# One place in SBUF for the keys of phase 2, with reordered instruction lists

**Trace summary.** One profiled execution on the slowest core, in us unless ns is written; L12 is line 12 of the kernel. 1 busy time (PEld: TensorE's weight loads), 2 busy tenths in 40 slices (PEclk: granted clock), 3 DMA queues, 4 the chain that ended last, 5 costly groups with the idle time before them and its releaser, 6 DMA issues.

```text
span 1127.6 us, 20323 instructions
## 1 busy us (share of the span) xinstructions
PE 1038.7 (92%) x5664; PEld 862.4 (76%) x5664; DVE 853.2 (76%) x1470; ACT 726.8 (64%) x2138; POOL 745.3 (66%) x630
## 2 busy tenths in 40 slices
PE   4378999998999998999988999999999999999997
PEld 2256877787877777778867888888888888888886
DVE  1778999999999999898686666766667766667662
ACT  1545555555645555565387777777777787778771
POOL 0297868786877767788346665567665667665664
PEclk9878999999999999999999999999999999999999
DMA  7835676657666776765898444334344234344321
GB/s 263 325 116 161 200 217 197 200 192 219 195 172 214 214 204 179 201 185 181 297 355 333 151 168 148 103 124 167 130 167 140 100 133 167 130 167 140 132 85 57
DMA packets 86085, 203.87 MB, mean 181 GB/s; under 512 B 12816, under 2 KB 31376, under 8 KB 83600
## 3 DMA queue, kind: packets, MB, share of 16 engines
q1 hardware_dynamic: 85312, 203.10, 54.9%
q10 hardware_dynamic: 720, 0.14, 0.1%
HBM read 129.77 MB, written 73.43 MB: 180 GB/s over the span
## 4 chain that ended last, share of the span: by engine, by line
PE 52%; DVE 15%; issue 7%; DMA 7%; POOL 4%; ACT 3%; SPq 1%; DVEq 0%; ACTq 0%; POOLq 0%
PE bank L950 40%; PE bank L942 7%; DVE a_lo L1788 3%; PE bank L1109 2%; PE bank L1110 2%; POOL xt L693 2%; DVE rs L1807 2%; DVE bank L1854 2%; DMA xin<-x_in 2%; POOL h L693 1%; DVE kvout L1788 1%; DVE bank L1877 1%; DMA q_dram<-q_out 1%; DVE stats L1795 1%; DMA cut_raw<-wo_t 1%
## 5 line engine op out<-in xcount | busy, mean ns | idle before, releaser
L950 PE MATMUL bank<-w_hi,a_hi 128*128 128x512 f32 x896 | 365.2, 408 | 49.7 <-DVE bank L1877 22.0
L950 PE MATMUL bank<-w_hi,a_lo 128*128 128x512 f32 x896 | 353.7, 395 | 0.0
L950 PE MATMUL bank<-w_lo,a_hi 128*128 128x512 f32 x896 | 352.8, 394 | 0.0
L950 PEld LDWEIGHTS bank<-w_hi,a_hi 128*128 128x128 f32 x896 | 169.7, 189 | 97.2 <-DVE bank L1877 27.7
L693 POOL TENSOR_TENSOR xt<-xt,stat 128x512 f32<-128x512 f32 x124 | 176.2, 1431 | 65.1 <-DMA xt<-x_t 47.2
L950 PEld LDWEIGHTS bank<-w_hi,a_lo 128*128 128x128 f32 x896 | 169.6, 189 | 37.6
L693 POOL TENSOR_TENSOR probs<-probs,rsum 128x512 f32<-128x512 f32 x128 | 132.7, 1042 | 96.5 <-DVE rsum L1964 96.4
L950 PEld LDWEIGHTS bank<-w_lo,a_hi 128*128 128x128 f32 x896 | 170.1, 190 | 28.7
L1511 ACT ACTIVATE probs<-bank,negmax 128x128 f32<-128x128 f32 x512 | 181.0, 372 | 9.1 <-DVE negmax L1958 8.1
L693 POOL TENSOR_TENSOR a_lo<-y,a_hi 128x512 fp32r<-128x512 f32 x96 | 124.0, 1292 | 85.9 <-ACT a_hi L1346 85.9
L1366 ACT ACTIVATE h<-xt,mod_now 128x128 f32<-128x128 f32 x240 | 99.1, 484 | 76.5 <-POOL xt L693 36.0
(11 more groups left out here) (98 smaller groups left out, 2084.2 us busy)
## 6 DMA issues: line engine op xcount, KB each, us to landing
kv_dram<-kvout SPq DMA_DIRECT2D x32, 768.0 KB, 3.6
xin<-x_in SPq DMA_DIRECT2D x32, 512.0 KB, 5.7
q_dram<-q_out SPq DMA_DIRECT2D x64, 256.0 KB, 2.9
q_in<-q_dram SPq DMA_DIRECT2D x32, 512.0 KB, 5.3
kt_in<-kv_dram SPq DMA_DIRECT2D x32, 512.0 KB, 3.6
x_res<-x_in SPq DMA_DIRECT2D x16, 1024.0 KB, 7.2
out<-x_res SPq DMA_DIRECT2D x32, 512.0 KB, 6.1
xt<-x_t SPq DMA_DIRECT2D x62, 256.0 KB, 4.8
```

Of the source, the lines that this page charges most:

```text
L950: last = pe.matmul(acc, a, w, start=(not adds and first and m == 0), stop=(final and m == 2), skip_group_check=adds)
```

**Timings so far.**

| what | us |
|---|---|
| time, median of 3 (lowest, highest) | 1132.86 (1132.14, 1135.5) |
| the profiled execution: its own time | 1129.38 |
| the profiled execution: its span in the trace | 1127.6 |
| TensorE (PE) busy, whole span | 1038.7 |
| VectorE, ScalarE, GpSimd busy | 853.2, 726.8, 745.3 |
| PE waits between 490 and 620 us: for pt_lo, for probs after exp, for q_in, for normalized probs | 1.9, 1.9, 1.8, 1.5 |

**Task.**

```python
# x (32,128,1024), one condition vector per sequence; 16 query heads, 4 key/value heads, 64 wide
scale, shift = split(cond @ W_ada.T + b_ada)
h = layernorm(x) * (1 + scale) + shift
q = rope(h @ Wq.T);  c = h @ Wkd.T;  k = rope(c @ Wku.T);  v = c @ Wvu.T
p = softmax(q @ k.T / 8)        # per head, 128 keys
out = x + (p @ v) @ Wo.T
```

**Patch.** The two tiles of keys, `kt_in0` and `kt_in1`, become one tile. The load of a sequence's keys now waits for all four score units of the sequence before it, where it waited for those of two before; the second sequence's two extra waits go, as the second tile's place goes. The lists of all five engines are put in a new order, in `attention_step` and at the change of phases. The amount of work on each engine and the bytes moved stay as they were.

```diff
-        kt_in = [over("kt_in0", [P, 2, PAIRS, 2, P], at + 2 * BANK * 4, F32R),
-                 over("kt_in1", [P, 2, PAIRS, 2, P], place["kvout"] + 12 * BANK * 4, F32R)]
+        kt_in = over("kt_in", [P, 2, PAIRS, 2, P], at + 2 * BANK * 4, F32R)
...
                 elif is_seq(s, 1):
                     sp.wait_ge(kv_stored, 16 * 4)
-                    sp.wait_ge(h_ready, 2 * B)
-                    sp.wait_ge(q_summed, LAST.count(3, 3))
...
-                wait(sp, s_done, s.count(UNITS, -UNITS))
-                sp.dma_start(kt_in[s.a][:].rearrange("p a i e n -> p (a i e n)").bitcast(F32),
+                wait(sp, s_done, s.count(UNITS, 0))
+                sp.dma_start(kt_in[:].rearrange("p a i e n -> p (a i e n)").bitcast(F32),
...
             def attention_step(p):            # DMA queue
-                load_q(p.seq(1))
+                load_kt(p.seq(1))
+                load_q(ahead.seq(0))
                 load_kt(ahead.seq(0))
-                load_v(p.seq(0))
-                load_residual(last)
-                load_q(ahead.seq(0))
                 store_rows(before, 0)
                 store_rows(before, 1)
+                load_residual(p)
                 load_v(p.seq(1))
-                load_kt(ahead.seq(1))
+                load_v(ahead.seq(0))
+                load_q(ahead.seq(1))
...
             def attention_step(p):            # GpSimd, its middle
                 left_low(last, A12_B21)
                 make_y_sum(last, 0)
+                normalize_probs(p.seq(0), 3)
                 make_y_sum(last, 1)
                 make_y_sum(last, 2)
+                make_y_sum(last, 3)
                 left_low(last, S1_T1)
-                normalize_probs(p.seq(0), 2)
-                normalize_probs(p.seq(0), 3)
-                make_y_sum(last, 3)
-                left_low(last, S2_T2)
...
# PE, change of phases: first scores
-            q_part(p15, S3_T3, range(0, 2))
             q_transposes(r0.seq(0), 1)
-            scores(r0.seq(0), 0)
-            q_part(p15, S3_T3, range(2, 4))
             scores(r0.seq(0), 1)
+            q_part(p15, S3_T3, range(0, 2))
             scores(r0.seq(0), 2)
+            q_part(p15, S3_T3, [2])
             scores(r0.seq(0), 3)
+            q_part(p15, S3_T3, [3])
...
# DMA queue, change of phases: these stores go ahead of the load of S1_T1
+            store_kv(p15.seq(1))
+            store_q(p15, 1)
             store_unit(p15, 1)
-            load_kt(r0.seq(1))
+            load_q(r1.seq(0))
             load_wo(S1_T1)
```

More of the change, by code:

```diff
@@ L237, in build @@
         x_res = [over(f"x_res{q}", [P, 2, 2, BANK], at + (1 + q) * 4 * BANK * 4) for q in range(2)]
-        assert place["modul"] <= at + 14 * BANK * 4 <= place["mod_now"]
+        assert at + 12 * BANK * 4 <= place["modul"]
         bank = [ctx.enter_context(nc.psum_tensor(f"bank{i}", [P, BANK], F32)) for i in range(8)]
@@ L643, in _ @@
             load_q(r0.seq(1))
+            store_unit(p15, 0)
+            load_kt(r0.seq(1))
+            store_kv(p15.seq(1))
+            store_q(p15, 1)
             store_unit(p15, 1)
-            load_kt(r0.seq(1))
+            load_q(r1.seq(0))
             load_wo(S1_T1)
-            store_q(p15, 1)
             load_kt(r1.seq(0))
-            load_q(r1.seq(0))
             store_unit(p15, 2)
             load_wo(S2_T2)
+            load_q(r1.seq(1))
             load_wo(S4_B22)
-            load_q(r1.seq(1))
             load_kt(r1.seq(1))
             load_v(r1.seq(0))
-            store_kv(p15.seq(1))
-            store_unit(p15, 3)
             store_q(p15, 2)
             store_q(p15, 3)
+            store_unit(p15, 3)
             load_residual(r0)
+            load_q(r2.seq(0))
             load_v(r1.seq(1))
-            load_q(r2.seq(0))
+            load_residual(r1)
             load_kt(r2.seq(0))
             load_wo(S3_T3)
-            load_kt(r2.seq(1))
+            load_q(r2.seq(1))
             load_wo(A22_T4)
+            load_v(r2.seq(0))
             def attention_step(p):
-                before, last, ahead = p.moved(-2), p.moved(-1), p.moved(1)
-                load_q(p.seq(1))
+                before, ahead = p.moved(-2), p.moved(1)
+                load_kt(p.seq(1))
+                load_q(ahead.seq(0))
                 load_kt(ahead.seq(0))
-                load_v(p.seq(0))
-                load_residual(last)
-                load_q(ahead.seq(0))
                 store_rows(before, 0)
                 store_rows(before, 1)
+                load_residual(p)
                 load_v(p.seq(1))
-                load_kt(ahead.seq(1))
+                load_v(ahead.seq(0))
+                load_q(ahead.seq(1))
             for j in range(2):
@@ L896, in _ @@
             make_y_sum(r0, 1)
+            left_low(r0, S1_T1)
             normalize_probs(r1.seq(0), 3)
-            left_low(r0, S1_T1)
             make_y_sum(r0, 2)
@@ L1083, in scores @@
                                   (qt_hi[:, c, 2 * m + i, :], qt_lo[:, c, 2 * m + i, :]),
-                                  [kt_in[s.a][:, t, c].rearrange("p e n -> p (e n)") for t in range(2)], True, True)
+                                  [kt_in[:, t, c].rearrange("p e n -> p (e n)") for t in range(2)], True, True)
                 last.then_inc(s_done, 1)
@@ L1208, in _ @@
             latent(p15, 1)
-            q_part(p15, A11_B11, range(0, 2))
+            q_part(p15, A11_B11, [0])
             kv(p15.seq(0))
-            q_part(p15, A11_B11, range(2, 4))
+            q_part(p15, A11_B11, range(1, 4))
+            k_transposes(p15.seq(0))
             q_part(p15, A12_B21, [0])
-            k_transposes(p15.seq(0))
-            q_part(p15, A12_B21, [1])
             kv(p15.seq(1))
-            q_part(p15, A12_B21, range(2, 4))
+            q_part(p15, A12_B21, range(1, 4))
             q_part(p15, S1_T1, range(HALF))
             q_part(p15, S2_T2, range(HALF))
-            q_part(p15, S4_B22, [0])
             k_transposes(p15.seq(1))
-            q_part(p15, S4_B22, range(1, 4))
+            q_part(p15, S4_B22, range(0, 2))
             q_transposes(r0.seq(0), 0)
+            q_part(p15, S4_B22, range(2, 4))
+            scores(r0.seq(0), 0)
+            q_transposes(r0.seq(0), 1)
+            scores(r0.seq(0), 1)
             q_part(p15, S3_T3, range(0, 2))
-            q_transposes(r0.seq(0), 1)
-            scores(r0.seq(0), 0)
-            q_part(p15, S3_T3, range(2, 4))
-            scores(r0.seq(0), 1)
             scores(r0.seq(0), 2)
+            q_part(p15, S3_T3, [2])
             scores(r0.seq(0), 3)
+            q_part(p15, S3_T3, [3])
+            prob_transposes(r0.seq(0), 0)
             q_part(p15, A22_T4, [0])
-            prob_transposes(r0.seq(0), 0)
-            q_part(p15, A22_T4, [1])
             q_transposes(r0.seq(1), 0)
             weighted_values(r0.seq(0), 0)
+            q_part(p15, A22_T4, [1])
             prob_transposes(r0.seq(0), 1)
@@ L1237, in _ @@
             q_part(p15, A22_T4, [2])
+            weighted_values(r0.seq(0), 1)
             scores(r0.seq(1), 0)
[L1239 removed]
             scores(r0.seq(1), 1)
             prob_transposes(r0.seq(0), 2)
+            q_part(p15, A22_T4, [3])
             scores(r0.seq(1), 2)
[L1243 removed]
+            scores(r0.seq(1), 3)
+            q_transposes(r1.seq(0), 0)
             prob_transposes(r0.seq(0), 3)
             weighted_values(r0.seq(0), 2)
[L1246 removed]
             o_part(r0, A11_B11, range(0, 2))
+            q_transposes(r1.seq(0), 1)
             prob_transposes(r0.seq(1), 0)
[L1249 removed]
+            weighted_values(r0.seq(0), 3)
             o_part(r0, A11_B11, [2])
[L1251 to L1252 removed]
+            prob_transposes(r0.seq(1), 1)
+            weighted_values(r0.seq(1), 0)
             scores(r1.seq(0), 0)
[L1254 removed]
             scores(r1.seq(0), 1)
             o_part(r0, A11_B11, [3])
[L1257 removed]
             prob_transposes(r0.seq(1), 2)
@@ L1260, in _ @@
             scores(r1.seq(0), 2)
+            scores(r1.seq(0), 3)
+            o_part(r0, A12_B21, [0])
+            q_transposes(r1.seq(1), 0)
             prob_transposes(r0.seq(1), 3)
             weighted_values(r0.seq(1), 2)
-            o_part(r0, A12_B21, [0])
-            scores(r1.seq(0), 3)
+            o_part(r0, A12_B21, range(1, 3))
+            weighted_values(r0.seq(1), 3)
+            o_part(r0, A12_B21, [3])
+            q_transposes(r1.seq(1), 1)
             prob_transposes(r1.seq(0), 0)
-            weighted_values(r0.seq(1), 3)
-            q_transposes(r1.seq(1), 0)
-            o_part(r0, A12_B21, range(1, 3))
             prob_transposes(r1.seq(0), 1)
-            q_transposes(r1.seq(1), 1)
+            weighted_values(r1.seq(0), 0)
             scores(r1.seq(1), 0)
-            weighted_values(r1.seq(0), 0)
             scores(r1.seq(1), 1)
-            o_part(r0, A12_B21, [3])
-            weighted_values(r1.seq(0), 1)
+            o_part(r0, S1_T1, range(0, 2))
             prob_transposes(r1.seq(0), 2)
```

(218 more changed lines are left out.)

108 lines of the change are left out of this document (49 added, 59 removed).

**Effect.** Run time went up by 0.54%.

The changed kernel is slower by half a per cent: 1138.44 us (median of 20 runs, 1128.76 to 1143.0) against 1132.28 us (20 runs, 1125.84 to 1136.47). The ratio is 1.0054, with a 95% interval from 1.0035 to 1.0072; that is 6.1 us of 1132. The profiled execution took 1140.43 us, its span is 1138.6 us.

A forecast was written before the change was run, and what follows sets the result against it. The prediction took TensorE to set the time in the steady part of phase 2. It summed 4.5 us won at the change of phases minus 1.3 at the end to 3.2, rounded to about 4: 1129 us, range 1122 to 1137.

The forecast's parts named there:

- The steady part keeps its length: Steady part of phase 2: TensorE busy 100.00 of 100 us, its work unchanged, so nothing won; only late keys could lose time.
- Half of the 8.7 us of idle time at the change of phases is won: Change of phases, 560 to 620 us: half of TensorE's 8.7 us idle time goes, about 4.5 us won.
- The 1.3 us at the end: End of the kernel: GpSimd's fourth sum of y ahead of the low part of S1_T1 costs some 1.3 us, once.
- The last 0.8 us of the forecast: DMA queue: fewer waits, for which the sum of 3.2 us was rounded up to about 4 us.
- The rival: Change of phases: with one place, three key loads each hold TensorE 3 us, 1142 us; slower by over 0.3% had chance 0.25.

**Why the prediction was wrong.**

The forecast was 1129 us, 4 us faster; measured were 6.1 us slower (ratio 1.0054, 1.0035 to 1.0072). The main cause is the new order at two places in the steady lists: in the DMA queue's, the load of the residual now stands between the output stores and the load of v; in GpSimd's, the fourth sum of y stands ahead of the low part of S1_T1. With the load of v moved ahead of the output stores, and the low part of S1_T1 ahead of the fourth sum again, and nothing else of the change touched, the kernel took 1134.21 us against 1132.95 before (ratio 1.0007, 0.9987 to 1.0028). By the traces, compared at equal amounts of work done, these two moves give back 2.1 and 1.3 us of the 6.0; another 1.7 us that came back lie at the change of phases, where the two kernels are the same, and so are variation from run to run.

**"The steady part keeps its length" failed.** I argued that TensorE is busy for 100.00 of 100 us there, that the change adds no work to it, and that only a late load of keys could cost time. No load of keys held TensorE there. What came late was v of a pair's second sequence. Four things stand in a row in the DMA queue's new list: a load of keys, which with one place waits for the last scores before it; two output stores; the load of the next residual into the place that these stores empty, which waits until they have landed; and then v. The stores were issued at 715.71 us, the residual's load at 723.89, v's at 724.49, and TensorE waited until 729.48 us, in all for 0.50 and 1.12 us in two steps of the profile. The prediction asked of keys alone whether they come late, and did not follow what stands ahead of each other load in its list. With the load of v moved ahead of the stores alone, both waits went, the loss against the kernel before from 640 to 1060 us fell from 2.7 to 0.6 us, and the ratio was 1.0024 (1.0003 to 1.0045). With two places for the keys instead, both waits went too, with the same 0.6 us left: it takes the one place and the list together. The Trainium skill says in "DMA: Bandwidth & Descriptors", section "Anatomy of one DMA — SWDGE (gpsimd) path", that DMA engines do not wait on semaphores and that any such wait happens on the issuing sequencer, ahead of dispatch; the trace agrees for this kernel's queue, which SyncE issues, with v issued 0.60 us after the residual's load and, when moved, 9 us ahead of it.

**"Half of the 8.7 us of idle time at the change of phases is won" failed.** TensorE was idle there for 9.1 us after the change. The waits took other names: the one of 1.8 us for q became 1.2 us for another q and 0.8 us for v, and those for exp and for normalized probabilities stayed at 1.9 and 1.2 us (from 1.9 and 1.5). In two other kernels with the same lists there, which differ from the changed one in the steady part alone, the idle time was 7.3 and 7.6 us: 1.4 us won at best, and in one of these two the granted clock fell there. I took half without a reason for half. With the DMA engines over 0.8 busy, a load put earlier made another one later: in a kernel with the load of q ahead of that of S2_T2's matrix, that of S4_B22's matrix behind those of keys and v, and v moved as above, both waits went, but the last stores and with them the residual came late, TensorE waited 3.2 us there, and the ratio went up to 1.0074.

**The 1.3 us at the end were right as a wait.** The wait for the low part of S1_T1 grew from 1.3 to 2.6 us, by one sum of 1.27 us, and went back to 1.3 us when the order was put back. As the waits for sums into the residual fell from 1.3 to 0.9 us there, TensorE's idle time behind 1060 us grew by 0.9 us only. What the step lacked is that the longer wait can bring half the clock with it: in two of the four profiles with the 2.6 us wait the 48 matmuls behind it ran slower (12.81 and 12.79 us in place of 11.23).

**The last 0.8 us of the forecast, put on fewer waits of the DMA queue, no run shows.** With one place the queue was held at the keys, and v behind them came late.

**The rival, three loads of keys that hold TensorE for 3 us each (1142 us), did not happen either.** The size was near, the mechanism another: the longest wait that a load of keys ended, in any profile, was 0.24 us.

What stays open: the two positions leave about 1 us, within the measurement. The traces put 0.6 us of it on TensorE's own pace: from 640 to 1060 us the kernel with both positions moved, busy throughout, falls behind the kernel before by 0.6 us, and so do the other five with the new compute lists and no wait there, with one place for the keys or two. Why the new order of the compute lists is that much slower is not shown. Kernels that mix new and old compute lists, and one with only the residual's load back ahead of the stores, were not tried. Nor do the runs settle how much the one place costs at the change of phases: with two places and the sum put back the ratio was 1.0024 (1.0006 to 1.0042), but its profile has a wait of 1.6 us for q there, where the other profile with two places has 0.3 us.

**What to carry to other kernels.**

In a list that issues in order, a load is as late as the slowest wait ahead of it; when a list is reordered, or a buffer is taken away, ask of every load what each step ahead of it waits for, and put a load that refills the place of a store behind all loads that could already go. A wait that is named after an engine but ends 0.4 us after that engine's instruction belongs to something else; here it was a load, which landed 0.09 us ahead of the matmul. And take no gain from idle time in a stretch where the DMA engines are nearly full unless you can name the wait that ends and show that no other takes its place.

**What the runs showed of the hardware.**

Idle time of TensorE can cost twice. After the wait of 2.6 us near the end the granted clock fell to 0.50, which is the lower of its two levels (1.2 GHz), in two profiles and stayed at 1.00 in two others with the same wait; where it fell the next 48 matmuls took 12.81 and 12.79 us, against 11.23 and 11.19 where it did not. After the wait of 1.2 to 1.3 us at that place, in four profiles, it did not fall. Around the change of phases it fell in four of the six variants of the changed kernel that were run, in one of them where TensorE had been busy for 1.68 of 4 us, and not in the profiles of the kernel before and of the changed kernel, with single waits of up to 1.8 us there.

Phase 1, the same in all eight kernels but for its last steps, reached its last pair between 541.0 and 546.0 us. Spans of single profiles thus say nothing about a change of 0.5%, while the time from that point to the end says more: 586.6 us before, and 6.0 us more in the changed kernel, 3.6, 2.8, 7.6, 5.0, 0.9 and 3.0 more in its six variants, where the ratios of the timed runs (times 1132 us) give 6.1, and 3.8, 2.7, 8.4, 4.4, 0.8 and 2.7.
